# Expert pairs of a decoder layer sorted in two parts instead of one

## What was changed

The pairs are sorted in two parts: groups 0 to 5 and groups 6 and 7. Part one has 55 blocks, part two 23, so there are 78 instead of 71. The steps of the blocks start at slot 131, eight steps to five slots, up to slot 160, and the rest run behind it. The list of part two is taken behind step 51, and part two starts with block 55. The sums of groups 0 to 5 come between the steps of part two, one every three steps from step 57 on; those of groups 6 and 7 stay behind the last step. So that blocks and mLSTM can be in work together, the blocks have tiles of their own for transposed rows (`eT_hi`, `eT_lo`), the tile of transposed activations has one buffer instead of two, `y2_rows` is one tensor for each part, and the expert weights are split at earlier slots, through other staging buffers.

```diff
-PARTS = ((0, GROUPS),)
+PARTS = ((0, GROUPS - 2), (GROUPS - 2, GROUPS))
-EXPERT_SLOTS = ((0, 66), (1, 82), (2, 125), (3, 129), (4, 131), (5, 133), (6, 135), (7, 137))
-LIST_SLOTS = ((0, ALL_SLOTS - 1),)
+EXPERT_SLOTS = ((0, 66), (1, 82), (2, 124), (3, 125), (4, 127), (5, 128), (6, 129), (7, 130))
+FIRST_STEP_SLOT = 131
+LIST_SLOTS = ((0, SLOTS), (1, ALL_SLOTS - 1))
+LIST_STEP = 51
...
 def steps_after(n):
-    return range(0, NB + 2) if n == ALL_SLOTS - 1 else range(0)
+    if n < FIRST_STEP_SLOT:
+        return range(0)
+    first = (n - FIRST_STEP_SLOT) * 8 // 5
+    return range(first, NB + 2 if n == ALL_SLOTS - 1 else (n + 1 - FIRST_STEP_SLOT) * 8 // 5)

 def combined_after(i):
-    return range(GROUPS) if i == NB + 1 else range(0)
+    first = FIRST_BLOCK[1] + 2
+    if i == NB + 1:
+        return range(PARTS[1][0], GROUPS)
+    g, r = divmod(i - first, 3)
+    return range(g, g + 1) if r == 0 and 0 <= g < PARTS[0][1] else range(0)
...
-    y2_rows = nc.dram_tensor("y2_rows", [TOKENS, DM], F32, kind="Internal").ap()
+    y2_rows = [nc.dram_tensor(f"y2_rows{p}", [n, DM], F32, kind="Internal").ap() for p, n in enumerate(PART_TOKENS)]
...
-        raws = [raw0, big[:, 5632:5632 + WX], big[:, 5632 + WX:5632 + 2 * WX]]
-        RAW_OF = (0, 0, 0, 0, 1, 2, 0, 1)
+        raws = [raw0, big[:, 0:WX], big[:, 5632:5632 + WX]]
+        RAW_OF = (0, 0, 0, 1, 0, 1, 0, 2)
...
+        eT_hi = sb("eT_hi", [P, 3, DM], F32R)
+        eT_lo = sb("eT_lo", [P, 3, DM], F32R)
...
         def xT(part, i):
-            return part[:, i % 2, 0:DM]
-        def aT(part, i):
-            return part[:, i % 2, DM:2 * DM]
+            return part[:, i % 2, :]
+        def aT(part):
+            return part[:, 2, :]
...
             def load_expert(e):
-                if RAW_OF[e]:
+                if RAW_OF[e] == 1:
+                    sp.wait_ge(S["scores_done"], SLOTS - GS)
+                if RAW_OF[e] == 2:
                     sp.wait_ge(S["oT_done"], SLOTS)
-                    sp.wait_ge(S["xT_done"], GROUPS)
...
             def take_lists(p):
...
+                first = PARTS[p][0] * GT
+                dve.wait_ge(S["lists_taken"], 4 * p + 3)
+                if first == 0:
+                    dve.tensor_scalar(token_of[:, mine], token_of[:, mine], float(PART_TOKENS[p] - 1), None, ALU.min)\
+                        .then_inc(S["lists_taken"], 1)
+                else:
+                    dve.tensor_scalar(token_of[:, mine], token_of[:, mine], float(first), float(-first),
+                                      ALU.max, ALU.add).then_inc(S["lists_taken"], 1)
...
 (DVE)
                         block_lists(p)
-                        take_lists(p)
                 if n + 1 < SLOTS:
                     weights(n + 1)
                 for i in steps_after(n):
                     if i == 0:
+                        take_lists(0)
                         lower_x(0)
                         lower_x(1)
                     step(i)
+                    if i == LIST_STEP:
+                        take_lists(1)
                     for c in combined_after(i):
                         combine(c)
...
 (PE)
-                for p, m in LIST_SLOTS:
-                    if n == m:
-                        transpose_lists(p)
                 for i in steps_after(n):
                     if i == 0:
-                        pe.wait_ge(S["blocks_named"], 2)
+                        transpose_lists(0)
                         pe.wait_ge(S["bias_step"], 6)
                         pe.wait_ge(S["ew_ready"], 2 * E)
                         transpose_rows(0)
                         transpose_rows(1)
                     step(i)
+                    if i == LIST_STEP:
+                        transpose_lists(1)
```

More of the change, by code:

```diff
@@ L215, in layers @@
         gate_bias = row_all[:, E:E + 2 * MH]
-        head_scale = sb("head_scale", [P, DM])
+        head_scale = row_all[:, E + 2 * MH:]
         gate_T = sb("gate_T", [P, 3 * KC, 2 * MH])
@@ L291, in layers @@
         source_i = sb("source_i", [P, 1], I32)
-        listing = sb("listing", [P, P, 2])
+        listing = big[:, 7168:7168 + 2 * P].rearrange("p (r k) -> p r k", k=2)
         expert_of = sb("expert_of", [P, max(PBLOCKS)])
@@ L327, in scaled_of, with passed_grid @@
             return big[:, 4608 + (i % NV) * DM:4608 + (i % NV + 1) * DM]
-        passed_grid = big[:, 5632:5632 + max(PBLOCKS) * E].rearrange("p (b e) -> p b e", e=E)
+        def passed_grid(p):
+            at_ = (big, 4608) if p == 0 else (early, 6160)
+            return at_[0][:, at_[1]:at_[1] + PBLOCKS[p] * E].rearrange("p (b e) -> p b e", e=E)
         def xT(part, i):
-            return part[:, i % 2, 0:DM]
-        def aT(part, i):
-            return part[:, i % 2, DM:2 * DM]
+            return part[:, i % 2, :]
+        def aT(part):
+            return part[:, 2, :]
         sums = [[grid(early, (3 * k + c) * GS * DM, GS, DM) for c in range(3)] for k in range(2)]
@@ L398, in w_cols, with y2_view @@
             return [slice(base + q * QF, base + (q + 1) * QF) for _, _, base in w_view]
+        def y2_view(j):
+            p = part_of_group(j)
+            first = (j - PARTS[p][0]) * GT
+            return y2_rows[p][first:first + GT, :].rearrange("(s p) d -> p s d", p=P)
         def out_stores(k, blocks):
@@ L442, in store_y2 @@
                 sp.wait_ge(S["y2_ready"], GS * (j + 1))
-                sp.dma_start(y2_rows[j * GT:(j + 1) * GT, :].rearrange("(s p) d -> p s d", p=P), y2)\
+                sp.dma_start(y2_view(j), y2)\
                     .then_inc(S["y2_stored"], 16)
             def load_expert(e):
-                if RAW_OF[e]:
+                if RAW_OF[e] == 1:
+                    sp.wait_ge(S["scores_done"], SLOTS - GS)
+                if RAW_OF[e] == 2:
                     sp.wait_ge(S["oT_done"], SLOTS)
-                    sp.wait_ge(S["xT_done"], GROUPS)
                 for before_e in range(e):
@@ L499, in _ @@
             load_expert(3)
-            load_context_rows(GROUPS - 1)
             load_expert(4)
             load_expert(5)
+            load_context_rows(GROUPS - 1)
             load_expert(6)
@@ L514, in load_sums @@
                     sp.wait_ge(S["place_i_ready"], GROUPS)
+                    sp.wait_ge(S["y2_stored"], 16 * GROUPS)
                 if g == PARTS[part][0]:
@@ L520, in load_sums @@
                                  .rearrange("(s p) d -> p s d", p=P)).then_inc(r_loaded[g % NR], 16)
-                sp.dma_start(sums[g % NR][2], y2_rows[g * GT:(g + 1) * GT, :].rearrange("(s p) d -> p s d", p=P))\
+                sp.dma_start(sums[g % NR][2], y2_view(g))\
                     .then_inc(r_loaded[g % NR], 16)
@@ L615, in constants @@
                 pool.wait_ge(S["row_ready"], 1)
-                pool.tensor_scalar(head_scale[:], row_all[:, E + 2 * MH:], 1.0, None, ALU.add).then_inc(S["row_ready"], 1)
+                pool.tensor_scalar(head_scale, head_scale, 1.0, None, ALU.add).then_inc(S["row_ready"], 1)
             def heads(j, s):
@@ L628, in heads @@
                 pool.wait_ge(S["head_norm_step"], 5 * n + 4)
-                pool.tensor_tensor(y2[:, s, :], y2[:, s, :], head_scale[:], ALU.mult).then_inc(S["head_norm_step"], 1)
+                pool.tensor_tensor(y2[:, s, :], y2[:, s, :], head_scale, ALU.mult).then_inc(S["head_norm_step"], 1)
                 pool.wait_ge(S["head_norm_step"], 5 * n + 5)
@@ L674, in fetch @@
                     p = part_of_block(i)
-                    pool.wait_ge(S["lists_taken"], 3 * (p + 1))
+                    pool.wait_ge(S["lists_taken"], 4 * (p + 1))
                     pool.wait_ge(S["y2_stored"], 16 * PARTS[p][1])
@@ L680, in fetch @@
                     pool.wait_ge(S["x_done"], i - NX + 1)
-                pool.indirect_dma_start(x_buf(i), None, y2_rows, bass.IndirectOffsetOnAxis(
+                pool.indirect_dma_start(x_buf(i), None, y2_rows[part_of_block(i)], bass.IndirectOffsetOnAxis(
                     ap=token_of[:, i:i + 1], axis=0)).then_inc(fetched[i % NX], 16)
@@ L898, in take_x @@
                 act.wait_ge(S["x_done"], i + 1)
-                act.activation(xT(yT_hi, i), rows_bank[:, 0:DM], ACT.Copy).then_inc(S["x_hi_ready"], 1)
+                act.activation(xT(eT_hi, i), rows_bank[:, 0:DM], ACT.Copy).then_inc(S["x_hi_ready"], 1)
             def gate_tanh(i):
@@ L908, in take_act @@
                 act.wait_ge(S["act_done"], i + 1)
-                act.activation(aT(yT_hi, i), act_bank[:, 0:FI], ACT.Copy).then_inc(S["act_hi_ready"], 1)
+                act.activation(aT(eT_hi), act_bank[:, 0:FI], ACT.Copy).then_inc(S["act_hi_ready"], 1)
             def take_down(i):
@@ L913, in take_down @@
                 if i in FIRST_BLOCK:
-                    act.wait_ge(S["lists_taken"], 3 * (part_of_block(i) + 1))
+                    act.wait_ge(S["lists_taken"], 4 * (part_of_block(i) + 1))
                 if i >= NV:
@@ L1283, in block_lists @@
                 dve.wait_ge(S["carry_ready"], CARRY + hi)
```

(31 more changed lines are left out.)

## The program it belongs to

```python
x = _layernorm(x + _L0_attn_ref(x, wq, wkv, wo, bo))           # 16 heads of 64, causal window
x = _layernorm(x + _L0_xattn_ref(x, ctx, ctx, w_i, b_i, ...))  # mLSTM, 4 heads, head norm
x = _layernorm(x + _L0_ffn_ref(x, router, gate_up, down, ...)) # mixture of experts

def _L0_ffn_ref(...):   # 4096 tokens, 8 experts, the best 2 for each token
    scores = softmax(flat @ router_weight.T + router_bias)
    topk_vals, topk_idx = jax.lax.top_k(scores, 2)
    gu = flat @ gate_up_proj + gate_up_bias         # 256 -> 512, for each expert
    gate = min(gu[..., :256], 7); up = clip(gu[..., 256:], -7, 7)
    act = (up + 1) * gate * sigmoid(1.702 * gate)
    out = sum over the two of topk_vals * (act @ down_proj + down_bias)
```

## Where the time went without the edit

| | before |
|---|---|
| median of three runs | 1233.27 us |
| profiled execution, its own time | 1231.78 us |
| its span in the trace | 1230.0 us |
| PE busy | 1018.7 us (83%) |
| DVE busy | 821.1 us (67%) |
| ACT busy | 645.1 us (52%) |
| POOL busy | 457.1 us (37%) |

### Its profile

The page is one execution under the profiler, slowest core; times in us unless marked ns, Lnnn a source line. Parts: engine busy times, 40 slices in busy tenths (PEclk is TensorE's granted clock), DMA queues, the critical chain, the costliest instruction groups (busy, mean ns, idle before and its releaser), DMA issues.

```text
span 1230.0 us, 23752 instructions
## 1 busy us (share of the span) xinstructions
PE 1018.7 (83%) x7352; PEld 821.2 (67%) x7352; DVE 821.1 (67%) x3231; ACT 645.1 (52%) x2223; POOL 457.1 (37%) x591
## 2 busy tenths in 40 slices
PE   5999999999999999999999999755318999999000
PEld 4788777778878777777877887633206888888000
DVE  6677568678768767867867876835225777777244
ACT  2656665676666675666567666444103444544122
POOL 6200002504413521630540341585435666665211
PEclk9999999999999999999999999855558999999655
DMA  5001000120100120021010010050002222222475
GB/s 188 12 19 35 20 18 19 35 61 6 34 33 19 21 76 19 19 55 42 19 36 18 8 36 29 28 136 18 18 3 70 94 90 91 93 91 74 159 229 171
DMA packets 68882, 68.87 MB, mean 56 GB/s; under 512 B 23062, under 2 KB 62000, under 8 KB 68762
## 3 DMA queue, kind: packets, MB, share of 16 engines
q1 hardware_dynamic: 59594, 48.60, 13.2%
q0 software_dynamic: 9168, 18.77, 4.9%
HBM read 49.31 MB, written 18.03 MB: 55 GB/s over the span
## 4 chain that ended last, share of the span: by engine, by line
PE 62%; DVE 13%; ACT 8%; POOL 7%; DMA 5%; issue 4%; SPq 0%; DVEq 0%; ACTq 0%; POOLq 0%
PE proj_bank L1535 13%; PE acc L1780 8%; PE proj_bank L1547 6%; PE acc L1587 5%; PE prob_bank L1599 4%; PE score_bank L1561 4%; PE prob_bank L1571 4%; ACT big L770 2%; PE proj_bank L1803 2%; PE prob_bank L1803 2%; PE log_bank L1637 2%; DMA early<-y_rows 2%; PE small_bank L1706 2%; PE acc L1776 1%; PE score_bank L1769 1%
## 5 line engine op out<-in xcount | busy, mean ns | idle before, releaser
L1535 PE MATMUL proj_bank<-wx 128*128 128x512 f32 x768 | 213.4, 413 | 13.2 <-ACT big L756 9.3
L770 ACT ACTIVATE big<-big,neg_max 128x128 f32<-128x128 f32 x512 | 198.3, 391 | 16.7 <-DVE neg_max L1034 16.5
L1535 PEld LDWEIGHTS proj_bank<-wx 128*128 128x128 f32 x768 | 135.7, 190 | 52.9 <-ACT big L756 13.1
L749 ACT ACTIVATE big<-proj_bank 128x512 f32<-128x512 f32 x128 | 76.4, 597 | 151.9 <-PE proj_bank L1535 151.9
L647 POOL DMA_INDIRECT pair_table<-pair,place_i x64 | 63.4, 990 | 241.3 <-DVE place_i L1275 225.1
L1054 DVE COPY big<-prob_bank 128x512 f32<-128x512 f32 x128 | 88.1, 688 | 75.5 <-PE prob_bank L1571 75.3
L1030 DVE CUSTOM_DVE_ANT_0 big<-score_bank,mask 128x128 f32<-128x128 f32 x512 | 117.7, 286 | 2.9 <-issue 2.8
L1547 PE MATMUL proj_bank<-wx 128*128 128x256 f32 x726 | 114.9, 295 | 2.8 <-ACT big L749 2.8
L1547 PEld LDWEIGHTS proj_bank<-wx 128*128 128x128 f32 x726 | 95.6, 192 | 10.3 <-ACT big L749 3.4
L770 ACT ACTIVATION_READ_ACCUMULATOR big<-big,neg_max 128x1 f32 x512 | 97.1, 190 | 0.0
L1047 DVE TENSOR_TENSOR big<-big,inv_denom 128x512 f32<-128x512 f32 x128 | 94.0, 735 | 4.4
(11 more groups left out here) (283 smaller groups left out, 2310.1 us busy)
## 6 DMA issues: line engine op xcount, KB each, us to landing
early<-pair_out SPq DMA_DIRECT2D x16, 512.0 KB, 5.0
big<-in_x_dram SPq DMA_DIRECT2D x8, 512.0 KB, 3.5
x_res<-in_x_dram SPq DMA_DIRECT2D x8, 512.0 KB, 3.6
x_res<-in_ctx_dram SPq DMA_DIRECT2D x8, 512.0 KB, 6.1
early<-in_ctx_dram SPq DMA_DIRECT2D x32, 128.0 KB, 2.8
y_rows<-early SPq DMA_DIRECT2D x8, 512.0 KB, 2.9
early<-y_rows SPq DMA_DIRECT2D x8, 512.0 KB, 6.2
out_dram<-early SPq DMA_DIRECT2D x8, 512.0 KB, 3.0
```

The source lines that it names most:

```text
L749: act.activation(qkT[:, q % 2, b, :], proj_bank[:], ACT.Copy).then_inc(S["block_out"], 1)
L770: act.activation(probs[:, k, h, :], probs[:, k, h, :], ACT.Exp, bias=neg_max[:, k, h:h + 1], scale=ATT_SCALE, accum_out=row_sum[:, k, h:h ...
L1535: last = pe.matmul(proj_bank[:], w[:, c, col:col + P], xT_[:, c, :], start=(k == 0), stop=(k == 3 * KC - 1))
```

## Forecast, written ahead of the run

Three stages in series fill the last 400 us: an mLSTM chain from engine to engine, PE-bound expert blocks, then eight sums. Terms: -89 + 20 + 33 + 15 + 12 - 57 = -66 us, giving 1167 us, between 1135 and 1203 us.

## Measured

The kernel now needs 2.1% more time.

The change makes the kernel slower: 1259.34 us (median of four runs, 1255.63 to 1261.59) against 1233.55 us for the kernel before in the same comparison; the ratio is 1.0208, 95% interval [1.0185, 1.0232]. The profiled execution took 1255.63 us, its span is 1253.9 us.

What follows compares the result with a forecast made beforehand.

Steps and rivals of the forecast that it cites:

- the first block starts: End of the mLSTM: blocks start once six groups' pairs are listed and expert weights split, about 840 us, 89 us earlier.
- seven more blocks: Expert blocks: seven more at 2.9 us each add 20 us.
- the stage behind the last block: End of the kernel: only two sums stay behind the last block, so this falls from 89.5 to 32 us, 57 us less.
- the mLSTM's work: Last mLSTM group: its work shares busy, in-order engines with the blocks, so 33 us are added back.
- waits: Blocks laid beside the last mLSTM group: waits that one step or slot hands to the other add 15 us.
- the sums: Six sums among the blocks: 27 us of DVE, about half taken by spare DVE time of 23 blocks; 12 us added.
- the drain: Last mLSTM group, from about 830 us, with blocks laid in: 33 us of mLSTM work and 15 us for waits.
- The other side: Interlock: 30 drain slots at 8 instead of 6.2 us, sums stopping blocks 4 us more each; about 1245 us; slower 0.07.

## Afterwards

### Why the prediction was wrong

I predicted 1167 us, faster by 66 us; measured were 1259.34 us, 2.1% slower than before. The mechanism of the gain was right and three of the sum's terms held: the first block starts 93.8 us earlier (89 forecast), seven more blocks of 2.9 us cost 20.3 us (20), and the stage behind the last block is 58.5 us shorter (57). What failed is the price of laying work of different stages into one order: 60 us forecast (33 for the mLSTM's work, 15 for waits, 12 for the sums), 157 us measured (75.0 in the drain, 20.7 at the list of part two, 61.3 among the sums).

**The main cause: each sum and each slot is a chain of hand-overs between engines, and every engine runs in program order, so the blocks stand still while the chain goes round.** The blocks alone had kept PE busy for 34.91 of 35 us. Laid together with other work, it was busy for 175 of 209 us in the drain, 31 of 44 us at the second list and 67 of 113 us among the sums. So of the 157 us that the blocks lost, PE stood idle for 93 us; for the other 64 us it was busy longer than these blocks take alone, with the mLSTM's work and at a granted clock of 0.77 to 0.92 instead of 1.00. The change had gained 93.8 + 58.5 = 152 us, and lost 157 us here and 20 us to the seven additional blocks. With the same work in another order, the time fell by 21 us (the sums' parts in three steps) and by 18 us (PE's first step of a slot moved ahead): so far experiments show the hand-overs to be the cause. For the rest of the idle time that is read from the waits and not shown by a run.

- **The sums, mis-sized by 49 us (12 forecast, 61.3 measured).** I had counted DVE's time and let spare DVE time take half of it. But DVE's statistics, POOL's scales and ACT's norm stand in one step, and ACT takes the next block's rows behind its norm: ACT waited 49.6 us for POOL's scales (7.7 us of it for the load of the first sum), and PE 43.0 us for rows. With POOL's part moved one step and ACT's two steps later, and nothing else, the kernel took 1237.86 us instead of 1259.34 us, and PE's wait fell to 18.5 us. The other 40 us stayed; in them DVE's own 4.4 us for a sum still held up the next step. With all eight sums put back behind the last block the kernel took 1248.94 us: where the change had put them they were a loss of 10 us, though the stage behind the last block was 47 us shorter for it.
- **The drain, mis-sized by 27 us (48 forecast, 75.0 measured for 46 blocks).** PE was idle for 34 of the 209 us, where I had put in 15 us for waits. The other 41 us of the 75, where I had put in 33 us, PE was busy with the mLSTM's work and at a granted clock of 0.90 to 0.92 instead of 1.00; how these 41 us divide between the two isn't settled. With one step of each slot placed ahead of the mLSTM's pieces on PE alone, the 46 blocks took 193.5 us instead of 208.4 us and the kernel 1241.05 us. With no step laid into the drain it took 1270.69 us, 11 us more than the change; but there block 0 started 14.6 us later than in the kernel before. Against the kernel before, laying blocks into the drain gained nothing, where my sum had 41 us (89 - 48): block 54 started at 1086.48 us before and at 1087.36 us in the change, with the second list's wait in it.
- **The second list, missing from the sum (20.7 us).** POOL writes the last pairs, waits for them to land (6.09 us), reads the list and issues the gathers, in one order; gathers issued five blocks ahead didn't cover that. With one step laid into each slot instead of eight into five the wait came at other blocks and the kernel took 1270.22 us; with gathers seven blocks ahead this stretch took 37.8 us instead of 43.9 us, but the time of 1255.25 us can't be told from the change's.
- **The other side was named, but its price was wrong for the sums.** The prediction's worst case was this interlock, with 8 us for a slot, 4 us more for each sum, and 1245 us in all. A slot took 7.2 us (208.4 us for 29), so there it was priced high enough; a sum cost 10.2 us (61.3 / 6), where the worst case had 6 us, and the second list wasn't in it. The chance of 0.07 for slower was too low because I had taken the busy shares of before for room that could be filled.

The Trainium skill, page "PSUM — Partial Sum Buffer", section "Engine vs sequencer instructions", says that the queues of ScalarE, VectorE and GpSimdE are strictly first in, first out. The trace agrees: ACT's norm, waiting for POOL for up to 14.7 us, held up the next block's rows, which were behind it.

The Trainium skill, page "Perfetto Trace Analysis", section "Optimization Strategy", says that where the most-contended engine changes over time, interleaving those regimes may improve performance. Here the interleaving of drain and blocks gained nothing against the kernel before; that of sums and blocks cost 10 us, and gained 11 us (1237.86 against 1248.94 us) once the sum was spread over three steps.

Spreading the sum and moving PE's step gained 21 and 18 us, in different stretches. Together they might bring the kernel to about 1220 us, below the 1233.55 us of before; that is an estimate from the two gains, and it wasn't tried.

### What to carry to other kernels

Low busy shares in a stage that is a chain of hand-overs need not be room for other work: put at the end of each of its pieces, the other work waits for the chain too, since every engine keeps the order of the program (here a block of 2.9 us laid into the drain still cost 2.2 us). Price such an overlay by the longest chain that stands between two pieces of the work that sets the pace, engine by engine. Spread a chain of three engines over three steps before counting any of it as hidden; here that gave back 21 of 61 us. If work is moved forward to shorten the end, compare its price in the new place (57.5 us here) with what the end gives back (47 us).

### What the runs showed of the hardware

- Idle gaps in PE cost twice: among the sums, where PE was busy for 67 of 113 us, the granted clock was 0.77 on average. Six matmuls of an up projection behind the first sum, from 1121.58 us on, took 2.56 us at a granted clock of 0.50 (1.2 GHz); at 1.00 (2.4 GHz) they take 1.39 us.
- The same scattered writes of pairs landed 4.83 us after the last one was issued in the kernel before, 6.09 us in the change and 12.10 us with all steps behind the drain. Why isn't known.
